# Involution: shifting the columns on the way back, with four product buffers and x1's statistics on ScalarE

**Profile.** The page is one execution under the profiler, slowest core; times in us unless marked ns, Lnnn a source line. Parts: engine busy times, 40 slices in busy tenths (PEclk is TensorE's granted clock), DMA queues, the critical chain, the costliest instruction groups (busy, mean ns, idle before and its releaser), DMA issues.

```text
span 7260.1 us, 149666 instructions
## 1 busy us (share of the span) xinstructions
PE 6877.6 (95%) x46372; PEld 5498.9 (76%) x46372; DVE 6228.3 (86%) x9722; ACT 3916.2 (54%) x6177; POOL 3781.3 (52%) x3588
## 2 busy tenths in 40 slices
PE   4999989999999998999989999899999999989999
PEld 4878668786787867878678786787867878678776
DVE  7998889888898888988889888898888987889876
ACT  2546655466554664546645465454664546645465
POOL 4970369703696036960369503795047940479403
PEclk9999999999999999999999999999999999999999
DMA  3000320004200041000410004100050000500002
GB/s 97 0 3 0 116 79 0 3 0 127 67 0 3 0 139 56 0 3 0 145 50 0 3 0 150 44 0 3 0 162 32 0 3 9 164 22 0 3 3 90
DMA packets 148990, 286.15 MB, mean 39 GB/s; under 512 B 9331, under 2 KB 10358, under 8 KB 148854
## 3 DMA queue, kind: packets, MB, share of 16 engines
q1 hardware_dynamic: 143142, 273.34, 11.8%
q10 hardware_dynamic: 5712, 11.01, 0.5%
HBM read 139.08 MB, written 134.22 MB: 38 GB/s over the span
## 4 chain that ended last, share of the span: by engine, by line
PE 92%; DVE 3%; issue 2%; POOL 1%; DMA 1%; ACT 1%; DVEq 0%; SPq 0%; ACTq 0%; POOLq 0%
PE ps L1023 12%; PE ps L996 12%; PE ps L875 10%; PE ps L927 9%; PE ps L978 9%; PE ps L888 9%; PE ps L917 7%; PE ps L1058 6%; PE ps L865 4%; PE ps L904 3%; PE ps L986 3%; PE ps L1069 3%; PE ps L975 2%; PE ps L901 1%; DMA X<-x_in 1%
## 5 line engine op out<-in xcount | busy, mean ns | idle before, releaser
L650 DVE TENSOR_TENSOR arena<-ps,arena 128x512 f32<-128x512 f32 (+2 forms) x2176 | 2424.5, 1152 | 10.9 <-PE ps L917 3.3
L369 POOL TENSOR_TENSOR arena<-arena 128x512 f32<-128x512 f32 x512 | 650.5, 1271 | 3023.1 <-DVE arena L775 2725.5
L334 POOL TENSOR_TENSOR place<-arena 128x768 f32<-128x768 f32 x1024 | 1866.7, 1823 | 444.0 <-DVE arena L650 440.3
L435 ACT COPY arena<-ps 128x1536 f32<-128x1536 f32 x512 | 734.2, 1434 | 527.4 <-PE ps L875 527.2
L996 PE MATMUL ps<-arena 128*128 128x257 f32 x4096 | 977.4, 381 | 13.0 <-DVE arena L729 13.0
L1023 PE MATMUL ps<-X,place 128*128 (+1 forms) x2048 | 933.5, 598 | 10.0 <-DVE arena L775 10.0
L927 PE MATMUL ps<-ident,place 128*128 128x128 f32 x6144 | 864.2, 277 | 8.3
L978 PE MATMUL ps<-wk_parts,arena 128*128 128x256 f16 x6144 | 827.3, 275 | 0.0
L996 PEld LDWEIGHTS ps<-arena 128*128 128x128 f32 x4096 | 736.2, 190 | 99.9 <-DVE arena L729 16.3
L875 PE MATMUL ps<-ident,xn 128*128 128x128 f32 x6144 | 781.3, 278 | 12.3 <-ACT arena L435 12.3
L875 PEld LDWEIGHTS ps<-ident,xn 128*128 128x128 f32 x6144 | 685.9, 143 | 113.7 <-issue 98.6
(11 more groups left out here) (116 smaller groups left out, 10097.8 us busy)
## 6 DMA issues: line engine op xcount, KB each, us to landing
out_dram<-X SPq DMA_DIRECT2D x256, 512.0 KB, 3.3
X<-x_in SPq DMA_DIRECT2D x235, 512.0 KB, 4.2
arena<-x_in ACTq DMA_DIRECT2D x21, 512.0 KB, 4.8
X<-arena SPq DMA_DIRECT2D x21, 512.0 KB, 4.1
place<-wqv_in SPq DMA_DIRECT2D x8, 512.0 KB, 3.6
arena<-wk_in SPq DMA_DIRECT2D x1, 256.0 KB
w_s<-w1t_in SPq DMA_DIRECT2D x1, 128.0 KB
w_s<-w2t_in SPq DMA_DIRECT2D x1, 72.0 KB
```

The costliest lines, as they stand in the source:

```text
L334: nc.gpsimd.tensor_tensor(sums[:, r % 2, :, :], prod[:, r % 2, 0:KW, :], prod[:, r % 2, KW:2 * KW, :], ALU.add).then_inc(sum_two, 1)
L435: nc.scalar.copy(ring[:, r:r + 2, :, :].rearrange("p r k c -> p (r k c)"), ps[:, XT_BANK:XT_BANK + 3, :].rearrange("p b n -> p (b n)")).th ...
L650: return nc.vector.tensor_tensor(prod[:, r % 2, lo:hi, :].rearrange("p k (g c) -> p (k g) c", c=GC), ps[:, W_BANK + r % 2, GROUPS * lo:GRO ...
```

**Starting point.**

| what | value |
|---|---|
| time, median of 3 runs (range) | 7256.58 us (7255.14 to 7259.43) |
| the profiled execution: its own time / its span | 7261.94 us / 7260.1 us |
| busy over the span: PE, PEld, DVE, ACT, POOL | 95%, 76%, 86%, 54%, 52% |
| chain that ended last: PE | 92% |
| VectorE's products (L650) | x2176, 2424.5 us busy |
| GpSimd's pair sums (L334) | x1024, 1866.7 us busy |
| mean granted TensorE clock | 0.977 |

**Task.**

```python
# block 1: x1 = x + involution(groupnorm(x))
y = einsum('oc,bchw->bohw', w1, x) + b1          # 256 -> 64 channels
y = conv_general_dilated(y, wd, ...) + bd        # depthwise 3x3
w = einsum('oc,bchw->bohw', w2, y) + b2          # 64 -> 144 = 16 groups x 9 taps
for kh in range(3):
    for kw in range(3):
        out = out + xp[:, :, :, kh:kh+H, kw:kw+W] * w[:, :, kh, kw][:, :, None, :, :]

# block 2: x1 + linear_attention(groupnorm(x1)), 8 heads
q, k, v = softplus(proj(Wq, bq)), softplus(proj(Wk, bk)), proj(Wv, bv)
kv = einsum('bpmn,bpcn->bpmc', k, v)
out = einsum('bpnm,bpmc,bpn->bpcn', q, kv, norm)
```

**Modification.** The ring keeps each row once, unshifted. A product is made at the pixel that its x value comes from, with the weight of the pixel that it goes to; the column shift follows on the way back, where the transposes take one of three permuted identities (`turns`) by the tap's column. For that the weights are made from `y2` shifted by a column (it now has zero columns at its sides), a matmul for each tap column, for two rows at once; the bias is masked at the edge by `inside_bf`. The products have four buffers, one for each row of a block, and the weights' PSUM banks alternate by row pair. GpSimd's third sum is made for rows 0 and 2 of a block only; for rows 1 and 3 TensorE turns that product by itself. x1's statistics move from VectorE's `bn_stats` to ScalarE: an Identity pass and a Square pass with accumulation over each half of a block, about the mean of `x`. `y` and `y2` have a PSUM bank each.

```diff
-ROWT = KW * CH
+ROWT = CH
+ARENA = RING * ROWT + BR * TAPS * CH
+SUM_ROWS = (0, 2)
+SUM_COUNT = len(SUM_ROWS)
...
-        ring = xt.rearrange("p (r k c) -> p r k c", r=RING, k=KW)
-        prod = arena[:, RING * ROWT:].rearrange("p (s k c) -> p s k c", s=2, k=TAPS)
+        ring = xt.rearrange("p (r c) -> p r c", r=RING)
+        prod = arena[:, RING * ROWT:].rearrange("p (s k c) -> p s k c", s=BR, k=TAPS)
...
-                    nc.gpsimd.tensor_tensor(sums[:, r % 2, :, :], prod[:, r % 2, 0:KW, :], prod[:, r % 2, KW:2 * KW, :],
-                                            ALU.add).then_inc(sum_two, 1)
-                    pool.wait_ge(w_last_ready, ROWS * i + row + 1)
-                    if not (first(s, 1) and r < 2):
-                        pool.wait_ge(last_used, ROWS * i + row - 1)
+                    ins = nc.gpsimd.tensor_tensor(sums[:, r % 2, :, :], prod[:, r, 0:KW, :], prod[:, r, KW:2 * KW, :], ALU.add)
+                    if r in SUM_ROWS:
+                        ins.then_inc(sum_two, 1)
+                    else:
+                        ins.then_inc(sum_done, 1)
+                    pool.wait_ge(w_last_ready, PAIRS * i + 2 * s + r // 2 + 1)
+                    if not first(s, 1):
+                        pool.wait_ge(last_used, ROWS * i + row - 3)
                     if r % 2 == 1 and not (isinstance(s, int) and s == NB - 1 and r == BR - 1):
                         pool.wait_ge(xt_evac, FILLS * (NB * i + s) + r // 2 + 2)
                     if first(s, 1) and r == 0:
                         pool.wait_ge(xt_evac, FILLS * NB * i + 1)
                     slot = (BR * par + r + 1) % RING
                     nc.gpsimd.tensor_tensor(
-                        prod[:, r % 2, TAPS - 1, :].rearrange("p (g c) -> p g c", c=GC),
-                        w_last[:, r % 2, :].unsqueeze(2).to_broadcast([P, GROUPS, GC]),
-                        ring[:, slot, KW - 1, :].rearrange("p (g c) -> p g c", c=GC), ALU.mult).then_inc(last_made, 1)
-                    pool.wait_ge(mult_done, ROWS * i + row + 1)
-                    pool.wait_ge(sum_two, ROWS * i + row + 1)
-                    nc.gpsimd.tensor_tensor(sums[:, r % 2, 0, :], sums[:, r % 2, 0, :], prod[:, r % 2, 2 * KW, :],
-                                            ALU.add).then_inc(sum_done, 1)
+                        prod[:, r, TAPS - 1, :].rearrange("p (g c) -> p g c", c=GC),
+                        w_last[:, r // 2, r % 2, :].unsqueeze(2).to_broadcast([P, GROUPS, GC]),
+                        ring[:, slot, :].rearrange("p (g c) -> p g c", c=GC), ALU.mult).then_inc(last_made, 1)
+                    if r in SUM_ROWS:
+                        pool.wait_ge(mult_done, ROWS * i + row + 1)
+                        pool.wait_ge(sum_two, SUM_COUNT * (NB * i + s) + SUM_ROWS.index(r) + 1)
+                        nc.gpsimd.tensor_tensor(sums[:, r % 2, 0, :], sums[:, r % 2, 0, :], prod[:, r, 2 * KW, :],
+                                                ALU.add).then_inc(sum_done, 1)
...
             def xt_out(i, b, par, f):
 
                 if not first(b, 2):
                     act.wait_ge(mult_done, ROWS * i + BR * b - 5 + 2 * f)
+                    act.wait_ge(last_made, ROWS * i + BR * b - 7 + 2 * f)
                 if first(b, 1) and f == 0:
                     act.wait_ge(ring_clear, i + 1)
                 act.wait_ge(xt_mm, FILLS * (NB * i + b) + f + 1)
                 r = par * BR + 2 * f
-                nc.scalar.copy(ring[:, r:r + 2, :, :].rearrange("p r k c -> p (r k c)"),
-                               ps[:, XT_BANK:XT_BANK + 3, :].rearrange("p b n -> p (b n)")).then_inc(xt_evac, 1)
+                nc.scalar.copy(ring[:, r:r + 2, :].rearrange("p r c -> p (r c)"), ps[:, XT_BANK + f, :]).then_inc(xt_evac, 1)
+
+            def sum_x1(i, b):
+
+                act.wait_ge(x1_done, PAIRS * i + 2 * b + 2)
+                for h in range(HALVES):
+                    xa = X[:, h, bass.ds(b * BP, BP)]
+                    nc.scalar.activation(unread[:, :], xa, ACT.Identity, bias=gn_neg[:, h:h + 1],
+                                         accum_out=x1_sums[:, 0, h, bass.ds(b, 1)])
+                    act.drain()
+                    ins = nc.scalar.activation(unread[:, :], xa, ACT.Square, bias=gn_neg[:, h:h + 1],
+                                               accum_out=x1_sums[:, 1, h, bass.ds(b, 1)])
+                    if h == 0:
+                        act.drain()
+                ins.then_inc(x1_summed, 1)
...
+                    if not starts and not first(s, 1):
+                        act.drain()
+                        sum_x1(i, s - 1)
 
                 block_steps(act, step)
+                act.drain()
+                sum_x1(i, NB - 1)
...
-                    dve.wait_ge(w_ready, ROWS * i + row + 1)
-                    if not (first(s, 1) and r < 2):
-                        dve.wait_ge(sum_done, ROWS * i + row - 1)
-                    nc.vector.tensor_copy(w_last[:, r % 2, :], ps[:, W_BANK + r % 2, NW - GROUPS:NW]).then_inc(w_last_ready, 1)
-                    def multiply(lo, hi, slot):
-
-                        kws = min(hi - lo, KW)
-                        places = ring[:, slot:slot + (hi - lo + KW - 1) // KW, 0:kws, :]
+                    dve.wait_ge(w_ready, PAIRS * i + 2 * s + r // 2 + 1)
+                    if not first(s, 1):
+                        dve.wait_ge(sum_done, ROWS * i + row - 3)
+                        dve.wait_ge(last_used, ROWS * i + row - 3)
+
+                    if r % 2 == 0:
+                        if not first(s, 1):
+                            dve.wait_ge(last_made, ROWS * i + row - 2)
+                        both = ps[:, W_BANK + r // 2, 0:2 * NW].rearrange("p (r n) -> p r n", r=2)
+                        nc.vector.tensor_copy(w_last[:, r // 2, :, :], both[:, :, NW - GROUPS:NW]).then_inc(w_last_ready, 1)
+
+                    def multiply(kh, rows, kws, slot):
+
+                        n = rows * kws
+                        lo = kh * KW
+                        places = ring[:, slot:slot + rows, :].unsqueeze(2).to_broadcast([P, rows, kws, CH])
+                        w = r % 2 * NW + GROUPS * lo
                         return nc.vector.tensor_tensor(
-                            prod[:, r % 2, lo:hi, :].rearrange("p k (g c) -> p (k g) c", c=GC),
-                            ps[:, W_BANK + r % 2, GROUPS * lo:GROUPS * hi].unsqueeze(2).to_broadcast(
-                                [P, GROUPS * (hi - lo), GC]),
-                            places.rearrange("p r k (g c) -> p (r k g) c", c=GC), ALU.mult)
+                            prod[:, r, lo:lo + n, :].rearrange("p (r k) (g c) -> p r k g c", r=rows, c=GC),
+                            ps[:, W_BANK + r // 2, w:w + GROUPS * n].rearrange("p (r k g) -> p r k g", r=rows, k=kws).unsqueeze(4)
+                            .to_broadcast([P, rows, kws, GROUPS, GC]),
+                            places.rearrange("p r k (g c) -> p r k g c", c=GC), ALU.mult)
 
                     if first(s, 1) and r == 0:
                         dve.wait_ge(xt_evac, FILLS * NB * i + 1)
                     above = (BR * par + r - 1) % RING
                     if above == RING - 1:
-                        multiply(0, KW, above)
-                        multiply(KW, 2 * KW, 0).then_inc(mult_two, 1)
+                        multiply(0, 1, KW, above)
+                        multiply(1, 1, KW, 0).then_inc(mult_two, 1)
                     else:
-                        multiply(0, 2 * KW, above).then_inc(mult_two, 1)
+                        multiply(0, 2, KW, above).then_inc(mult_two, 1)
                     if r % 2 == 1 and not (isinstance(s, int) and s == NB - 1 and r == BR - 1):
                         dve.wait_ge(xt_evac, FILLS * (NB * i + s) + r // 2 + 2)
-                    if not (first(s, 1) and r < 2):
-                        dve.wait_ge(last_used, ROWS * i + row - 1)
-                    multiply(2 * KW, TAPS - 1, (BR * par + r + 1) % RING).then_inc(mult_done, 1)
+                    multiply(2, 1, KW - 1, (BR * par + r + 1) % RING).then_inc(mult_done, 1)
...
-                    if not first(s, 1):
-                        dve.wait_ge(x1_done, PAIRS * i + 2 * s)
-                        stat(s - 1)
...
-                dve.drain()
-                stat(NB - 1)
-                groupnorm_start()
+                dve.wait_ge(x1_summed, NB * (i + 1))
+                nc.vector.tensor_reduce(x1_tot[:, :, :], x1_sums[:, :, :, :], mybir.AxisListType.X, ALU.add)
+                dve.drain()
+                nc.vector.tensor_scalar(x1_tot[:, :, :], x1_tot[:, :, :], 1.0 / PIX, None, ALU.mult)
+                dve.drain()
+                nc.vector.tensor_tensor(x1_sq[:, :], x1_tot[:, 0, :], x1_tot[:, 0, :], ALU.mult)
+                nc.vector.tensor_tensor(mean_var[:, :, 0], x1_tot[:, 0, :], gn_mean[:, :], ALU.add)
+                dve.drain()
```

(118 more changed lines are left out.)

18 lines of the change are left out of this document (8 added, 10 removed).

**Outcome.** The edit saved 3.3% of the run time.

The kernel takes 7014.57 us (median of 4 runs, 7009.73 to 7016.76), against 7256.3 us before on the same chip: a ratio of 0.9665, interval 0.9649 to 0.9682. That is 242 us less; the forecast was 7015 us.

The account below looks back on a forecast made before the run. The prediction took TensorE, 99.76% busy in the first stage, as the bound: 256 blocks x 1.2 us = 307 us less, 38 and 24 us back, 7256.6 - 245 = about 7012 us. It predicted 7015 us, range 6920 to 7150.

Parts of the forecast that it names:

- the others must follow: Steady blocks: GpSimd's busy time falls from 12.2 to about 10.7 us, VectorE's from 12.0 to about 10.5, both under 11.3.
- loosen their waits: Steady blocks: four product buffers loosen the waits of GpSimd and VectorE; no size given.
- 0.15 us a block: Steady blocks: allowance for ScalarE's sums delaying the halo row that depthwise matmuls wait for; 38 us back in all.
- The forecast's way to the other side: Added ScalarE passes cost about 1.5 us each, depthwise matmuls wait, about 7390 us; chance of slower 0.09.
- 1.0 to 1.46 us less a block: TensorE's net saving in a first-stage block, about 1.2 us; over 256 blocks 307 us less.
- the removed transposes: TensorE's forward transposes fall from 24 to 8 a block; 16 fewer at 0.12 us each save 1.95 us.
- The four added turns: TensorE, each block: four more transposes for the odd rows' third tap give back 0.49 us.
- The weights' matmuls: TensorE: four instructions of 144 columns a pair become six of 96, adding 0 to 0.45 us a block.
- The block before: First stage, kernel before: a block of four rows every 12.49 us (3014.04 to 3026.53), 256 blocks in all.
- The end of each image: 3 us an image allowed because the last sums now precede the second normalisation; 24 us in all.
- the forecast's net 1.05 us a block: Per-block saving of about 1.2 us on TensorE, with 0.15 us allowed back for ScalarE's sums.
- 24 us back at the images' ends: Total given back for the last sums preceding the second normalisation, at 3 us an image.

**Why the forecast was right in its time, and where its terms were wrong.**

**The main cause.** In the involution TensorE was 99.76% busy, and 16 of its 24 forward transposes a block of four rows are gone: a block takes 11.83 us instead of 12.60, which is 167 of the 248 us between the profiled executions of the two kernels. With the transposes put back (done three times) and everything else of the change kept, TensorE is at 100%, a block takes 12.86 us, and the kernel takes 7265.8 us beside 7267.1 for the kernel before: nothing is left of the 242 us. The second part of the gain lies at the images' starts, told below, and most of that does not come from the transposes.

**What it hangs on.** With the 16 transposes left out of the kernel before, it takes 7223.02 us beside 7267.1, only 0.6% less, with GpSimd at 98.8%. In the changed kernel, two product buffers instead of four bring it to 7235.59 us beside 7256.86, and the third sum on every row brings it to 7110.21 us beside 7267.1, a loss of about a third of the gain. So the cut needs the four buffers and, for its full worth, GpSimd's two dropped sums; the parts don't add up, since putting the transposes back or taking two of the buffers away each loses over nine tenths of the gain. The forecast had GpSimd's and VectorE's relief as a condition ("the others must follow"), which holds for GpSimd; with the statistics put back on VectorE the time is the same. It gave the four buffers half a sentence ("loosen their waits"), and they turned out to be as necessary as the transposes. With two buffers TensorE has the same gap in every block of the steady stretch, 1.44 us on average. The Trainium skill, page "Perfetto Trace Analysis", section "Optimization Strategy", says that the same gap repeating on the engine that should be saturated can mean too few buffers. The run with two buffers agrees.

**The wait: the step that failed.** The forecast counted no wait on TensorE in the kernel before, and allowed 0.15 us a block in the kernel after, for ScalarE's sums holding up the halo row that the depthwise matmuls need. In the kernel after the wait is for GpSimd's ninth product of the block's last row, behind VectorE's products. Its bracket in the trace is 0.51 us in the block shown and 0.49 us on average, but it costs more: a transpose shows as 0.27 us and the next one starts 0.11 us after it, so idle time behind its shown end leaves out a part. With the forward transposes done three times TensorE never waits there; a block takes 12.86 us, of which the sixteen transposes are 1.75, and the remaining 11.11 us put the wait at 0.71 of the 11.83 us. The kernel before had a smaller wait of this kind inside its 99.76%. TensorE in order of time, kernel before, the ten turns of one row where nothing holds them up, and the ten of a block's last row:

```profile
3019.74 0.60 PE L917 MATMUL ps<-ident,arena 128*128 128x128 f32 x4
3020.18 0.82 PE L927 MATMUL ps<-ident,place 128*128 128x128 f32 x6
...
3023.96 0.65 PE L917 MATMUL ps<-ident,arena 128*128 128x128 f32 x4
3024.64 0.87 PE L927 MATMUL ps<-ident,place 128*128 128x128 f32 x6
```

The six follow the four after 0.44 us in the first row and after 0.68 us in the last, where GpSimd's third sum lets them go. Against the same groups where nothing holds them up this came to some 0.37 us a block, the mean of 216 blocks. So the wait grew by 0.34 us where the forecast allowed 0.15.

ScalarE's sums have no part in it. With the sums off ScalarE and the statistics back on VectorE the time is the same, 7020.34 us beside 7267.1 (ratio 0.9659 beside 0.9665), and in the kernel after the depthwise matmuls wait for ScalarE only at the start of each image, 3.7 us in all. The forecast's way to the other side, added passes of 1.5 us each, did not come about either: each took 0.72 us and another 0.19 us for reading the accumulator. With the next block's first weights made 0.44 us earlier, the wait's bracket fell to 0.18 us, but the depthwise matmuls began to wait for ScalarE, and the kernel took 7029.11 us beside 7256.86 (ratio 0.9688): the two loops lie close to each other.

**TensorE's work: within the range, by terms that were off.** The forecast said 1.0 to 1.46 us less a block, about 1.2. Without the waits just priced a block went from 12.23 to 11.11 us, 1.1 us less. The terms, from start to start and as means of 216 blocks: the removed transposes gave 1.78 us (the two fills took 1.40 and 1.31 us and take 0.49 and 0.44), not 1.95. The four added turns cost 0.44 us, sized at 0.49: six turns in a row take 0.65 us where four took 0.44. The weights' matmuls, allowed 0 to 0.45 us, cost 0.34 with the bias (0.84 us a pair, for 0.67), and the turns behind them give 0.11 us back. Six instructions of 96 columns take 0.71 us, 0.12 us each, where four of 144 columns took 0.45 us, 0.11 us each, so fewer streamed columns bought nothing. The Trainium skill, page "TensorE: Matmul & The Clock Gate", section "LDWEIGHTS (loading the stationary operand)", says that a weight load's time goes by its columns and not by its rows. The trace agrees: loads of 128 columns have a mean of 184 ns with 64 rows before and of 191 ns with 128 rows after.

**The block before: taken from one block alone.** The forecast read 12.49 us from two starts, one block apart; the mean of 27 blocks is 12.60. It did not change the saving, which was summed from the parts.

**The start of each image: not in the forecast.** From the first matmul of an image's involution to the third depthwise group it takes 9.1 us less, 72 us in all images. Before, as means of the eight images, the second twelve transposes waited 1.54 us for ScalarE's copy, and the depthwise matmuls 2.60 us, since they shared a PSUM bank with `y`. Behind that wait TensorE ran the first depthwise group at a granted clock of 0.57 on average, mostly its lower level (1.2 GHz): the twelve instructions started over 4.26 us. After, with a wait of 0.47 us there, it ran them at 1.00 (2.4 GHz), over 2.48 us. With the transposes put back but the new banks kept, 58 of the 72 us stay gained: most of this gain is the waits and the clock behind them, and less is the transposes. That the separate banks are what ended the waits is read from the traces; they were not taken away by themselves.

**The end of each image: about as allowed.** TensorE's gap from the last turn to the first k matmul grew from 10.19 to 11.44 us, 1.25 us an image where 3 were allowed. With the sums off ScalarE it is 10.14 us.

In sum, and by the two traces: at the forecast's net 1.05 us a block the 216 blocks of the steady stretch (the third to the thirtieth depthwise group of each image) would have given 227 us and gave 167, 60 too few; 0.19 us a block of that is the wait and 0.09 the work. The other 40 blocks, with 24 us back at the images' ends, would have given 18 us and gave 85, 67 too many. The two misses very nearly cancelled. That the time fell on the forecast is chance to that extent.

**What to carry to other kernels.**

Where several engines are all over 95% busy, a cut on the one that sets the time is worth only what the next engine and the buffers let through: price the cut, then each neighbour's work, and then draw the ring of waits that the buffer count closes, since that ring can bind with every engine below 90%. Look for pieces outside the steady loop too: the start of each image gave 72 of the 248 us between the two traces. A busy share close to 100% can still hold a wait: compare the same group of instructions from start to start where it is held up and where it is not. A wait that is removed is followed by the next one behind it, so read from the trace how far behind that is before moving an instruction.

**What the runs showed of the hardware.**

Float32 transposes through a column-shifted identity take no longer than those through the plain one: 0.44 us for four in either kernel. VectorE's products read a ring row broadcast over three taps at the same price as three stored rows (1748 ns for 1536 elements, as 1747 ns before). A float32 transpose shows as 0.27 us while the next starts 0.11 us after it, so a bracket of 0.49 us of idle time on TensorE stood for 0.71 us of a block. Each of ScalarE's accumulating passes of 512 elements shows as 722 ns and a second instruction of 186 ns that reads the accumulator.
